# Alignment in two parts: scores at a period's end, turning and output in the middle of the next

### What is the reference?

```python
# alignment, once per sequence
attn = softmax(x @ ctx.T)
x = tanh(concat([x, attn @ ctx], -1) @ W + b) + x
# three layers; layer 0 takes keys and values from ctx, layers 1 and 2 from q itself
for i in range(3):
    Q, K, V = relu(q @ Wq + bq), relu(k @ Wk + bk), relu(v @ Wv + bv)   # 4 heads of 64
    out = softmax(masked(Q @ K.T / 8)) * query_mask @ V + q
    enc = gamma * (out - mean) / (std + eps) + beta
    enc = leaky_relu(enc @ Wff[i] + bff[i], 0.2) + enc
    q = k = v = enc
```

### Which lines change?

The alignment is opened in the periods 0, 1 and 2 of a round: its context is split in mid-period, and its scores and exponentials stand at the end, behind the mixing. It is closed in the next period: the division follows the norm's transposes, and the turning, output and tanh follow the keys. The output moves from bank 4 to banks 0 and 1, one for each half, the turned probabilities from bank 5 to bank 7; tanh of the first half waits for that half alone. The subtraction that makes the low part of the encoded input moves on GpSimd from the following period to the end of its own. Where the attending unit is of layer 0, the normalisation's steps on VectorE go ahead of the maxima. New waits of TensorE (normed, turned, align_turned, align_taken, align_sent) guard the shared banks; the waits of aligned_last go.

```diff
-        BANK_NATURAL, BANK_K, BANK_AL_X = 4, 4, 4
+        BANK_NATURAL, BANK_K = 4, 4
-        BANK_ZT, BANK_FF = 7, 7
+        BANK_ZT, BANK_FF, BANK_AL_TURN = 7, 7, 7
+        BANK_AL_X = 0
 # the common list of steps
+                def opened_at(k):
+                    if k == -1:
+                        return unit(0, 0, 1) if isinstance(it, int) and it == 0 else None
+                    if k == 0:
+                        return unit(it, 0, 2)
+                    return unit(it + 1, 0, k - 1) if k in (1, 2) else None
-                if k == 1:
-                    aligned = unit(it, 0, 2)
-                elif k in (2, 3):
-                    aligned = unit(it + 1, 0, k - 2)
+                opening, closing, closed = opened_at(k), opened_at(k - 1), opened_at(k - 2)
+                if k == 0:
+                    closing = None
-                step("align_split", aligned)
+                step("align_sent", closed)
                 step("scores_0", attend)
-                step("maxes_0", attend)
+                if attend is not None and attend.l == 0:
+                    step("spread", feed)
+                    step("maxes_0", attend)
+                else:
+                    step("maxes_0", attend)
+                    step("spread", feed)
                 step("values_0", attend)
                 step("scores_1", attend)
-                step("spread", feed)
-                step("encode_first_low", project)
                 step("exps_0", attend)
                 step("values_1", attend)
-                step("maxes_1", attend)
+                if attend is not None and attend.l == 0:
+                    step("center", feed)
+                    step("maxes_1", attend)
+                else:
+                    step("maxes_1", attend)
+                    step("center", feed)
                 step("exps_1", attend)
                 step("natural", project)
+                step("align_taken", opened_at(k - 1))
                 step("queries", project)
-                step("center", feed)
                 step("norm", feed)
+                step("align_rest", closing)
...
                 step("norm_parts", feed)
+                step("align_split", opening)
                 step("queries_out", project)
                 step("keys", project)
+                if closing is not None:
+                    step("normed", feed)
+                    step("turned", attend)
+                step("align_turn", closing)
+                step("keys_out", project)
+                step("align_turn_out", closing)
+                step("align_out", closing)
                 step("row", project)
-                step("keys_out", project)
                 step("row_out", project)
-                step("align_split_low", aligned)
+                step("align_add", closing)
+                step("align_turned", closing)
                 step("feed", feed)
                 step("feed_out", feed)
-                step("align_scores", aligned)
                 step("leak", feed)
-                step("align_probs", aligned)
                 step("encode", feed)
                 step("mix", attend)
-                step("align_turn", aligned)
-                step("align_out", aligned)
+                step("align_scores", opening)
+                step("align_probs", opening)
                 step("encode_first", coming)
+                step("align_parts", opening)
 # TensorE
             def align_turn(u):
                 pe.wait_ge(al_p_rd, u.b + 1)
-                pe.wait_ge(cw_rd, u.b + 1)
                 for s in range(ST):
-                    mm = pe.transpose(ps[0:T_CTX, BANK_AL_SCORES, s * P:(s + 1) * P], align_p[:, s, :], ident[:])
+                    mm = pe.transpose(ps[0:T_CTX, BANK_AL_TURN, s * P:(s + 1) * P], align_p[:, s, :], ident[:])
+            def normed(u):
+                pe.wait_ge(lnt_rd, u.n * DT + DT)
+            def turned(u):
+                pe.wait_ge(ptd_rd, u.n * 2 + 1)
+                pe.wait_ge(pta_rd, u.n * 2 + 1)
+            def align_turned(u):
+                pe.wait_ge(al_pt_rd, u.b + 1)
+            def align_taken(u):
+                pe.wait_ge(cw_rd, u.b + 1)
+            def align_sent(u):
+                pe.wait_ge(th_rd, u.b * DT + DT)
             def align_out(u):
...
                     if m == 0:
+                        pe.wait_ge(cw_rd, u.b + 1)
                         pe.wait_ge(al_pt_rd, u.b + 1)
-                mm.then_inc(al_x_mm, 1)
+                    pe.matmul(out, cw[0:T_CTX, m * P:(m + 1) * P], align_pt[0:T_CTX, :], start=False, stop=True).then_inc(al_x_mm, 1)
 # VectorE: the scores' maximum stays in align_probs
+            def align_rest(u):
                 dve.wait_ge(al_e_rd, u.b * ST + ST)
                 dve.reciprocal(align_rsum[:], align_sum[:]).then_inc(al_rs_rd, 1)
                 dve.wait_ge(al_rs_rd, u.b + 1)
                 dve.tensor_tensor(align_p[:], ...).then_inc(al_p_rd, 1)
 # GpSimd
-            def encode_first_low(u):
-                if u.l > 0:
-                    return
+            def encode_first(u):
                 for m in range(DT):
                     pool.wait_ge(x0hi_rd, u.b * DT + (m + 1))
                     pool.tensor_tensor(enc_lo[u.c][:, m, :], ...).then_inc(x0lo_rd, 1)
```

More of the change, by code:

```diff
@@ L207, in encoded @@
             return u.it * (CHAINS * (LAYERS - 1)) + ((u.l - 1) * CHAINS + u.c + 1)
[L209 to L221, removed]
         def projected_with(u):
@@ L227, in projected_with, with in_first_round @@
             if u.c == 2:
-                return u.it * PER_ROUND + 2
-            return u.it * PER_ROUND + (u.c + 3 - PER_ROUND)
+                return u.it * PER_ROUND + 1
+            return u.it * PER_ROUND + (u.c + 2 - PER_ROUND)
+        def in_first_round(u):
+            return isinstance(u.it, int) and u.it == 0
         def key_blocks(l):
@@ L255, in period @@
                     coming = None
-                aligned = None
                 k = l * CHAINS + c
-                if k == 1:
-                    aligned = unit(it, 0, 2)
-                elif k in (2, 3):
-                    aligned = unit(it + 1, 0, k - 2)
+                opening, closing, closed = opened_at(k), opened_at(k - 1), opened_at(k - 2)
+                if k == 0:
+                    closing = None
                 def step(name, u):
@@ L313, in run_steps @@
                 first = unit(0, 0, c)
-                for name in ("align_split", "align_split_low", "align_scores", "align_probs", "align_turn", "align_out"):
+                for name in ("align_split", "align_parts", "align_scores", "align_probs", "align_rest", "align_turn", "align_turn_out",
+                             "align_out", "align_add"):
                     do(name, first)
@@ L397, in align_scores @@
                 pe.wait_ge(ctlo_rd, u.b + 1)
-                pe.wait_ge(al_pt_rd, u.b)
                 if projected_with(u) is not None:
                     pe.wait_ge(q_rd, projected_with(u))
+                else:
+                    pe.wait_ge(cw_rd, u.b)
                 for k in range(DT):
@@ L412, in align_turn @@
                 pe.wait_ge(al_p_rd, u.b + 1)
+                if in_first_round(u):
+                    pe.wait_ge(al_pt_rd, u.b)
+                for s in range(ST):
+                    mm = pe.transpose(ps[0:T_CTX, BANK_AL_TURN, s * P:(s + 1) * P], align_p[:, s, :], ident[:])
+                mm.then_inc(al_pt_mm, 1)
+            def normed(u):
[6 more added lines that the diff above has]
+            def align_taken(u):
                 pe.wait_ge(cw_rd, u.b + 1)
-                for s in range(ST):
-                    mm = pe.transpose(ps[0:T_CTX, BANK_AL_SCORES, s * P:(s + 1) * P], align_p[:, s, :], ident[:])
-                mm.then_inc(al_pt_mm, 1)
+            def align_sent(u):
+                pe.wait_ge(th_rd, u.b * DT + DT)
             def align_out(u):
@@ L420, in align_out @@
                 pe.wait_ge(xlo_rd, u.b + 1)
-                pe.wait_ge(th_rd, u.b * DT)
-                if projected_with(u) is not None:
-                    pe.wait_ge(kraw_rd, projected_with(u) * DT)
+                if in_first_round(u):
+                    pe.wait_ge(th_rd, u.b * DT)
                 for m in range(DT):
+                    out = ps[:, BANK_AL_X + m, 0:S]
                     for k in range(DT):
-                        three(bank2(BANK_AL_X)[:, m, :], wa_hi[:, k, m * P:(m + 1) * P], wa_lo[:, k, m * P:(m + 1) * P],
-                              xt_hi[:, k, :], xt_lo[:, k, :], k == 0, False)
+                        three(out, wa_hi[:, k, m * P:(m + 1) * P], wa_lo[:, k, m * P:(m + 1) * P], xt_hi[:, k, :], xt_lo[:, k, :],
+                              k == 0, False)
                     if m == 0:
+                        pe.wait_ge(cw_rd, u.b + 1)
                         pe.wait_ge(al_pt_rd, u.b + 1)
-                    mm = pe.matmul(bank2(BANK_AL_X)[:, m, :], cw[0:T_CTX, m * P:(m + 1) * P], align_pt[0:T_CTX, :],
```

(33 more changed lines are left out.)

### Where does the old version spend its time?

How to read it: one execution, slowest core, us unless ns; L and a number is a source line. 1 busy time by engine, 2 the same in 40 slices (tenths; PEclk the granted TensorE clock), 3 DMA queues, 4 the chain that set the end, 5 groups by cost and what they waited for, 6 DMA issues and landing times.

```text
span 3166.5 us, 73019 instructions
## 1 busy us (share of the span) xinstructions
PE 2897.9 (92%) x23552; PEld 2667.6 (84%) x23552; DVE 2261.7 (71%) x8029; ACT 1926.7 (61%) x5889; POOL 1092.9 (35%) x1540
## 2 busy tenths in 40 slices
PE   4999898999999998999999998999999998989885
PEld 4989898988889898988889898988888898988874
DVE  4767776777777777777777776777777777767673
ACT  2656666666666665666666665666666666666552
POOL 1333333333333333333433333333333333333321
PEclk8999999999999999999999999999999999999996
DMA  2000000000000000000000000000000000000000
GB/s 78 7 22 7 27 5 24 6 22 14 15 22 7 28 1 27 5 24 14 15 22 7 28 1 28 5 24 14 15 20 9 22 7 28 5 24 9 9 11 4
DMA packets 62462, 52.39 MB, mean 17 GB/s; under 512 B 20451, under 2 KB 62115, under 8 KB 62117
## 3 DMA queue, kind: packets, MB, share of 16 engines
q1 hardware_dynamic: 62116, 47.69, 5.1%
HBM read 30.89 MB, written 16.78 MB: 15 GB/s over the span
## 4 chain that ended last, share of the span: by engine, by line
PE 60%; issue 14%; DVE 12%; ACT 7%; POOL 7%; DMA 0%; POOLq 0%; SPq 0%; ACTq 0%; DVEq 0%
PE ps L384 12%; PE ps L547 10%; PE ps L385 9%; PE ps L386 9%; PE ps L512 7%; PE ps L531 6%; PE ps L557 3%; POOL final L737 2%; DVE ff L885 2%; PE ps L447 2%; PE ps L431 1%; DVE ln_lo L880 1%; DVE nmax L818 1%; ACT ff L682 1%; DVE ln_hi L877 1%
## 5 line engine op out<-in xcount | busy, mean ns | idle before, releaser
L662 ACT ACTIVATE prob<-ps,nmax 128x256 f32<-128x256 f32 (+1 forms) x1536 | 524.2, 428 | 464.2 <-DVE nmax L818 464.1
L818 DVE TENSOR_REDUCE nmax<-ps 128x2 f32<-128x512 f32 (+1 forms) x768 | 397.9, 560 | 71.6 <-PE ps L512 69.5
L824 DVE COPY prob_t<-ps 128x512 f32<-128x512 f32 (+1 forms) x384 | 231.0, 601 | 145.5 <-PE ps L531 137.3
L531 PE MATMUL ps<-ident,prob 128*128 128x128 f32 (+1 forms) x2560 | 312.9, 274 | 0.3 <-ACT prob L662 0.3
L729 POOL TENSOR_TENSOR std<-var,half 128x2 f32<-128x2 f32 x192 | 134.7, 701 | 462.5 <-DVE var L832 459.5
L531 PEld LDWEIGHTS ps<-ident,prob 128*128 128x128 f32 (+1 forms) x2560 | 288.1, 143 | 0.7 <-ACT prob L662 0.7
L675 ACT ACTIVATE ln_t<-ps,cols 128x256 f32<-128x256 f32 x384 | 196.1, 562 | 144.2 <-PE ps L557 144.2
L384 PE MATMUL ps<-ln_hi,w_hi 128*128 128x256 f32 x768 | 238.3, 310 | 40.3 <-DVE ln_lo L880 40.3
L808 DVE TENSOR_SCALAR none_keep<-any_keep 128x1 f32<-128x1 f32 x192 | 29.6, 154 | 280.0 <-ACT keep_row L647 280.0
L885 DVE SCALAR_TENSOR_TENSOR ff<-ff 128x256 f32<-128x256 f32 x384 | 177.4, 501 | 65.5 <-ACT ff L682 65.5
L682 ACT ACTIVATE ff<-ps,cols 128x256 f32<-128x256 f32 x384 | 161.2, 471 | 95.3 <-PE ps L386 95.3
(11 more groups left out here) (246 smaller groups left out, 9324.5 us busy)
## 6 DMA issues: line engine op xcount, KB each, us to landing
out_t<-final SPq DMA_DIRECT2D x64, 256.0 KB, 2.6
xt_a<-in_x_t SPq DMA_DIRECT2D x22, 256.0 KB
xt_b<-in_x_t SPq DMA_DIRECT2D x21, 256.0 KB
xt_c<-in_x_t SPq DMA_DIRECT2D x21, 256.0 KB
prob_t<-in_w_qkvf SPq DMA_DIRECT2D x6, 512.0 KB, 4.2
ct_a<-in_ctx_t SPq DMA_DIRECT2D x22, 77.0 KB
cn_a<-in_ctx_n SPq DMA_DIRECT2D x22, 77.0 KB
ct_b<-in_ctx_t SPq DMA_DIRECT2D x21, 77.0 KB
```

Of the source, the lines that this page charges most:

```text
L531: mm = pe.transpose(bank2(j)[0:n, b, s * P:(s + 1) * P], prob[:, s, j, t:t + n], ident[:])
L662: act.activation(prob[:, s, j, 0:n], bank2(2 * s + j // 2)[:, j % 2, 0:n], ACT.Exp, bias=nmax[:, s, j:j + 1]).then_inc(p_rd, 1)
L818: dve.tensor_reduce(nmax[:, s, 2 * pair:2 * pair + 2], bank2(2 * s + pair)[:, :, 0:n], AX.X, ALU.max, negate=True).then_inc(max_rd, 1)
L824: dve.tensor_copy(prob_t[0:n, j, 0:nb, :], bank2(j)[0:n, 0:nb, :]).then_inc(ptd_rd, 1)
```

### How long did it take before?

| | |
|---|---|
| median of three runs | 3166.71 us (3161.48 to 3181.35) |
| profiled execution, its own time | 3168.32 us |
| its span | 3166.5 us |
| mean granted TensorE clock | 0.974 of full |
| busy: TensorE matmul / VectorE / ScalarE / GpSimd | 92% / 71% / 61% / 35% |
| chain that ended last: TensorE / issue / VectorE / ScalarE / GpSimd | 60% / 14% / 12% / 7% / 7% |
| one alignment, from its first transpose (1524.81) to its first matmul on the turned probabilities (1525.90) | 1.09 us |

### Did it help?

New time over old: 1.0243, so slower.

The changed kernel takes 3247.08 us (3244.62 to 3249.07) against 3168.32 us for the kernel before in the same comparison: a ratio of 1.0243, 95% interval 1.0209 to 1.0277. It is 2.4% slower; 3050 us was forecast.

The account below looks back on a forecast made before the run. TensorE, busy 92% of the span in one fixed order, was taken as the bound. About 188 us of waits gone, less 45 to 63 for a new wait and 15 met sooner, gave net about 115: 3050 us, range 2990 to 3115.

Parts of the forecast that it names:

- the story of a slower end: Strongest way to lose: VectorE, ScalarE and feed-forward delays over 3.5 us an alignment give near 3200 us; chance 0.05.
- the maximum behind the mixing: On VectorE, the scores' maximum now follows the whole mixing; one of three delays together feared over 3.5 us an alignment.
- the alignment's exponentials ahead of the unit's: On ScalarE, they precede the attending unit's exponentials; one of three delays together feared over 3.5 us an alignment.
- the feed-forward held up: The alignment's turned probabilities delay the feed-forward; one of three delays together feared over 3.5 us an alignment.
- the 119.3 us of waits for it: TensorE's three waits for the encoded input's low part, 60.6 + 30.3 + 28.4 us; nearly all should go.
- 15 us for waits that TensorE meets sooner: Estimated deduction for TensorE's waits for the normalised input and the exponentials, met sooner because other waits went.
- the three kinds of wait that were to bring 188 us: TensorE's waits for the encoded input's low part, the softmax's division and the feed-forward's low part; about 188 us saved.
- align_p: TensorE's wait for the softmax's division, 39.3 us; forecast to go, with mixing and later work put behind the scores.
- the feed-forward's wait for its low part: TensorE's 40.3 us wait, mostly in the short first-layer periods; 30 us counted as going.
- the new wait for the turned probabilities: TensorE waits for their copy, behind the keys' eviction on ScalarE: 0.7 to 1.0 us, 45 to 63 over 63 alignments.

### Why was the prediction wrong?

**The main cause.** The change was forecast to save 115 us and cost about 79 us, 2.4%. In the three periods of a round in which the attending unit is of the first layer, two new orders act together. GpSimd makes the alignment's low parts (enc_lo and xt_lo) ahead of the next unit's square root of the variance, which so starts 2.0 to 3.15 us after its operand is ready, where it was 0.08 us. VectorE takes the second half's score maxima behind the normalised input z, which needs that square root. So ScalarE's second exponentials and all that follows wait for GpSimd. Either order undone lifts the loss: with VectorE's old order in the changed kernel it took 3166.9 us, and with the square root put first on GpSimd, chain a's subtraction left in place, 3171.2 us; the changed kernel takes 3247.1 and the kernel before about 3170. That pair explains the loss. Without it the kernel is level with the one before and not 115 us faster; the second step and the term below tell why.

**The step that failed first: VectorE's new order was not in the sum.** I put the alignment's exponentials and the scores' maximum into the story of a slower end, with 3200 us and a chance of 0.05, and let pass that the unit's own maxima now wait out the normalisation: in the sum it stood at nothing. That order was worth 80 us as the changed kernel stands. What I had named for a slower end (the maximum behind the mixing, the alignment's exponentials ahead of the unit's, the feed-forward held up) was all still in the kernel with VectorE's old order, at 3166.9 us, so none of it makes these 80 us.

**The step that failed second: moving enc_lo to the period's end was booked as pure gain.** I argued that the subtraction, no longer behind another unit's work on GpSimd, would be on time, and that nearly all of the 119.3 us of waits for it would go. 71 us went; 47.9 us stayed, before the queries of chains b and c, each wait ending 0.10 us after the subtraction. And now the other unit's square root stands behind the subtractions on GpSimd: it starts as they end, 3.1 us after its operand was ready, and TensorE's waits for z rose from 16.2 to 88.0 us. With the square root put ahead of all the subtractions and VectorE's old order, z's waits came to 41.5 us instead of 94.3 with the old order alone, but those for enc_lo to 106.2 us instead of 48.1. That kernel took 3201.2 us, 34 more than with the old order alone; part of this goes with a lower granted clock (0.966 to 0.978 instead of 0.984 to 0.987). The two chains want the same engine in the same 3 us.

**The term that was mis-sized: 15 us for waits that TensorE meets sooner.** Measured in the changed kernel: z up by 72 us, res (the attention's result) by 33 us, the evicted probabilities and the natural copy 33 us together, some 138 us. On the other side, the three kinds of wait that were to bring 188 us fell by 128. The wait for res is, by the order of the steps, cover that was taken away (no run puts it back): in period 3 the alignment's output used to follow the mixing on TensorE and gave VectorE time to finish it; now the next scores follow at once, and period 4 rose from 14.84 to 16.82 us. Moving that output behind the feed-forward removed nearly all of this wait and moved as much into the wait for the turned probabilities; the time stayed at 3247.4 us.

**What held.** align_p fell from 39.3 to 3.4 us, the feed-forward's wait for its low part by 21 us (30 were counted), and the new wait for the turned probabilities came to 39.3 us, beside the 45 to 63 forecast. Even so, without the VectorE order the split of the alignment is no gain, 3166.9 us, ratio 0.9981 (0.9951 to 1.0011): TensorE's listed waits are 282 us there against 262 before, and a granted clock of 0.985 instead of 0.974 (share not granted times span: 47 us against 82) makes up for it, by that estimate.

### What carries over to other kernels?

When work moves to another place in an in-order engine's list, ask what now stands behind it, not only what it no longer stands behind; a small instruction (here a 0.7 us square root) can be the one that two engines wait for. An instruction whose operands are ready should not be placed behind one that waits on a third engine, unless that engine is sure to be on time. And TensorE's waits can't be summed as a gain when other engines form a chain of nearly the same length: here 128 us of them went and 178 us of others came.

### What was not expected of the hardware?

The granted clock moved whole results here. The new VectorE order alone, put into the kernel before, cost 50 us (3223.1 us, ratio 1.0164) with nearly the same listed waits but a mean granted clock of 0.959 instead of 0.974: two stretches of a round at about 0.57 instead of one. Ahead of one, TensorE had been idle for 2.57 us (for enc_lo), ahead of the other for 1.38 us (for align_p), waits of a length that the kernel before has as well. In the low stretch the matmuls follow each other at 0.21 us instead of 0.12. That the clock alone made those 50 us is argued from the shares withheld, which fit the whole span and a single round, and not shown by a run.

The Trainium skill, page "TensorE: Matmul & The Clock Gate", section "Part 1: The HAM clock gate", says that the clock is gated to 1.2 GHz when TensorE has been idle and 2.4 GHz when it is busy. The rows agree in the two levels: matmuls of one shape stand 0.21 us apart in a stretch granted 0.57, most of it at the lower level, and 0.12 us apart in stretches granted 1.00.
